# Transpose copies shared between VectorE and ScalarE, and weight loads issued in halves, in a three-pass layer on eight cores

## The chip, the cores and the metric

One Trainium2 chip, all eight of its cores, each with its own 1,024 of the 8,192 tokens; nothing is exchanged between cores. The time is the device time of the slowest core in microseconds. In the profile PE is TensorE's matmul, PEld its weight load, DVE is VectorE, ACT ScalarE, POOL GpSimd, SP SyncE; a name with a q behind it is that engine's queue. psb in the code is `ps` in the profile, trp is `tr`.

## What is computed

A macaron layer: half a feed-forward product with dequantized weights, a masked product with GELU, and the first again, each behind a layer norm and added to x.

```python
def ffn(x):                                  # D = 4096
    w = (qweight * scales + scaled_zeros).reshape(D, D)
    return einsum('bsi,oi->bso', x, w) + bias
def attn(x):
    a = einsum('ds,td->st', w1, w2) * sparse_mask
    return gelu(einsum('bds,st->bdt', x, a) + b2)
x = x + 0.5 * ffn(layernorm(x))              # pass p = 0
x = x + attn(layernorm(x))                   # pass p = 1
x = x + 0.5 * ffn(layernorm(x))              # pass p = 2
```

## The kernel before

The program has two parts. The first, up to about 1640 us, is untouched: it transposes w2, dequantizes and transposes the feed-forward weights into `wdqT`, and computes the masked product `amat`, all in bf16 in HBM.

The second part holds x of 512 tokens in SBUF (`x_sb`, four token tiles of 128, fp32) and runs twice (u = 0, 1) through the three passes (p = 0, 1, 2). A pass has two stages.

*Transpose stage.* For each token tile j: ScalarE sums x (AF.Copy with an accumulator, L467, pass 0 only; in the others VectorE has the sum from `sumcols`, L557) and sums its squares (AF.Square, L474), writing the elements to a scratch. VectorE makes mean and variance of them (L565 to L574), ScalarE takes the root (L480), VectorE the reciprocal (L580) and writes the normalized tile in bf16 to `h_tmp` (L585), which has one buffer. The PE transposes `h_tmp` in 32 blocks of 128x128 into the four PSUM buffers `trp` (L510), and VectorE copies each block into `hT` (L596). The counter `p2_tr` counts transposes, `p2_trv` copies: the PE waits ahead of transpose tg until copy tg - 4 is done (L509), and ahead of the first matmul of the pass until all 128 are done.

*Matmul stage.* For each of eight groups oc of 512 output columns: SP has loaded the weights of the group to one of two slots of `mv` (L427 for pass 1, L439 for the others, 4 MB; a load waits until the matmuls of group g - 2 are done), the PE runs over the 128-row chunks and the four tiles (L530) and adds the bias (L540), VectorE adds the result to x (L610), in pass 1 behind a GELU of ScalarE (L492). The next group waits for these evictions, since all four PSUM banks of `psb` are in use. In pass 1 only the chunks with mask entries are loaded and multiplied (5 to 8 of 32).

Every engine's work is written out by hand in the order in which its queue takes it. On ScalarE's queue the order of a stage is, for j = 0 to 3: (Copy,) Square, root; then, in pass 1, the GELUs. There is no planner.

Of the kernel before, what the change touches and what calls it, by code (L numbers as in the profile page):

```python
# [15 lines left out]
NC = 32  # L16
# [84 lines left out]
def build_nc():  # L101
# [21 lines left out]
    def sem1(name):  # L123
        return es.enter_context(nc.semaphore(name))
# [7 lines left out]
    p1_ev = sem1("p1_ev")  # L132
    p2_tr = sem1("p2_tr")
    p2_trv = sem1("p2_trv")
    p2_pe = sem1("p2_pe")
    p2_ev = sem1("p2_ev")
    p2_gl = sem1("p2_gl")
# [14 lines left out]
    p1_st = semn("p1_st", 2)  # L152
    x_ld = sem1("x_ld")
    mv_ld = semn("mv_ld", 2)
    st_out = sem1("st_out")
    td_ld = sem1("td_ld")
    td_st = sem1("td_st")
# [3 lines left out]
    with es:  # L161
# [7 lines left out]
        with nc.Block() as block:  # L169
# [218 lines left out]
            with _ES() as es_2:  # L388
# [11 lines left out]
                @block.sync  # L400
                def _(sync):
                    sync.wait_ge(p1_pe, NK)
                    sync.wait_ge(p1_ev, NK)
                    sync.wait_ge(p1_st[0], 16 * ((NK + 1) // 2))
                    sync.wait_ge(p1_st[1], 16 * (NK // 2))
                    sync.wait_ge(q_dq, 1024)
                    sync.wait_ge(q_st[0], 256)
                    sync.wait_ge(q_st[1], 256)

                    for u in range(2):  # L410
                        if u == 1:
                            sync.wait_ge(st_out, 64)
                        for j in range(NT):
                            sync.dma_start(
                                out=x_sb[:, j * D:(j + 1) * D],
                                in_=x_in[u * 512 + j * 128:
                                         u * 512 + (j + 1) * 128, :],
                            ).then_inc(x_ld, 16)
                        for p in range(3):
                            for oc in range(8):  # L420
                                g = G_base(u, p) + oc
                                if g >= 2:
                                    sync.wait_ge(p2_pe, g - 1)
                                sl = (g % 2) * NC * 512
                                if p == 1:
                                    S0, nk = ATT_SC[oc][0], len(ATT_SC[oc])
                                    sync.dma_start(  # L427
                                        out=mv[:, sl:sl + nk * 512]
                                            .rearrange("p (c t) -> p c t", t=512),
                                        in_=amat.rearrange("(c p) t -> p c t",  # L430
                                                           p=128)
                                            [:, S0:S0 + nk,
                                             oc * 512:(oc + 1) * 512],
                                    ).then_inc(mv_ld[g % 2], 16)
                                else:
                                    if (u, p, oc) == (0, 0, 0):
                                        sync.wait_ge(q_st[0], 256)
                                        sync.wait_ge(q_st[1], 256)
                                    sync.dma_start(  # L439
                                        out=mv[:, sl:sl + NC * 512]  # L440
                                            .rearrange("p (c t) -> p c t", t=512),
                                        in_=wdqT.rearrange("(c p) o -> p c o",
                                                           p=128)
                                            [:, :, oc * 512:(oc + 1) * 512],
                                    ).then_inc(mv_ld[g % 2], 16)
                        sync.wait_ge(p2_ev, (u * 3 + 3) * 32)
                        for j in range(NT):
                            sync.dma_start(
                                out=y_out[u * 512 + j * 128:
                                          u * 512 + (j + 1) * 128, :],  # L450
                                in_=x_sb[:, j * D:(j + 1) * D],
                            ).then_inc(st_out, 16)
                    sync.wait_ge(st_out, 128)

                @block.scalar
                def _(s):
                    for u in range(2):
                        for p in range(3):
                            for j in range(NT):
                                a0 = A_base(u, p, j)  # L460
                                v0 = V_base(u, p, j)
                                s.wait_ge(ac_ln, a0)
                                if p == 0:
                                    s.wait_ge(x_ld, 64 * (u + 1))
                                    if u == 1:
                                        s.wait_ge(p2_ev, 96)
                                    s.activation(sq_scr[:], x_sb[:, j * D:(j + 1) * D],  # L467
                                                 AF.Copy,
                                                 accum_out=stats[:, j:j + 1]
                                                 ).then_inc(ac_ln, 1)  # L470
                                    s.wait_ge(ac_ln, a0 + 1)
                                else:
                                    s.wait_ge(p2_ev, E_base(u, p - 1) + 29 + j)
                                s.activation(sq_scr[:], x_sb[:, j * D:(j + 1) * D],  # L474
                                             AF.Square,
                                             accum_out=stats[:, 4 + j:5 + j]
                                             ).then_inc(ac_ln, 1)
                                tvar_idx = 3 if p == 0 else 4
                                s.wait_ge(ve_ln, v0 + tvar_idx)
                                s.activation(stats[:, 16 + j:17 + j],  # L480
                                             stats[:, 4 + j:5 + j],
                                             AF.Sqrt,
                                             bias=stats[:, 12 + j:13 + j],
                                             scale=1.0 / D).then_inc(ac_ln, 1)
                            if p == 1:
                                for oc in range(8):
                                    for j in range(NT):
                                        l = oc * 4 + j
                                        s.wait_ge(p2_pe, G_base(u, 1) + oc + 1)
                                        if l >= 2:  # L490
                                            s.wait_ge(p2_ev, E_base(u, 1) + l - 1)
                                        s.activation(  # L492
                                            gel[:, (l % 2) * 512:(l % 2) * 512 + 512],
                                            psb[j][:],
                                            AF.Gelu).then_inc(p2_gl, 1)

                @block.tensor
                def _(t):
# [3 lines left out]
                    for u in range(2):  # L502
                        for p in range(3):
                            for j in range(NT):
                                t.wait_ge(ve_ln, V_base(u, p, j) + cV(p))
                                for ic in range(NC):
                                    tg = tr_base(u, p) + j * 32 + ic
                                    if tg >= 4:
                                        t.wait_ge(p2_trv, tg - 3)  # L509
                                    t.transpose(trp[tg % 4][:],  # L510
                                                h_tmp[:, ic * 128:(ic + 1) * 128],
                                                ident_bf[:]).then_inc(p2_tr, 1)
                            for oc in range(8):
                                g = G_base(u, p) + oc
                                if oc == 0:
                                    t.wait_ge(p2_trv, tr_base(u, p) + 128)
                                t.wait_ge(mv_ld[g % 2], mv_slot_done(u, p, oc))
                                t.wait_ge(p2_ev, E_base(u, p) + 4 * oc)
                                if p == 1:
                                    t.wait_ge(p2_gl, u * 32 + 4 * oc)  # L520
# [5 lines left out]
                                else:  # L526
                                    chunks = list(range(NC))
                                for ii, ic in enumerate(chunks):
                                    for j in range(NT):
                                        t.matmul(  # L530
                                            psb[j][:],
# [17 lines left out]
                def _(v):  # L549
                    for u in range(2):  # L550
                        for p in range(3):
                            for j in range(NT):
# [37 lines left out]
                                                ).then_inc(ve_ln, 1)  # L590
                                if j == 0:
                                    v.wait_ge(p2_pe, G_base(u, p))
                                for ic in range(NC):
                                    tg = tr_base(u, p) + j * 32 + ic
                                    v.wait_ge(p2_tr, tg + 1)
                                    v.tensor_copy(  # L596
# [50 lines left out]
```

## Time and profile before

| | us |
|---|---|
| median of the 2 runs | 3324.25 |
| the two runs | 3332.57 and 3315.93 |
| the profiled execution | 3334.2 |
| its span on the slowest core (core 6) | 3332.7 |
| spans of all cores | 3261.2 to 3332.7 |
| first part | up to about 1640 |

| engine | busy us | share of the span |
|---|---|---|
| PE | 2059.9 | 62% |
| PEld | 952.5 | 29% |
| DVE | 922.7 | 28% |
| ACT | 168.5 | 5% |
| POOL | 83.9 | 3% |

The profile is of one execution on its slowest core. Matmuls are pipelined, so the busy time of a row counts overlaps once, while the duration of one instruction contains them: 128 matmuls of 0.4 us follow each other faster than that. A wait is listed with what ended it.

### The profile page before, as it was taken

Reading aid. Unit: us, or ns where it says so; the run is one execution under the profiler, and the core shown is the slowest. Engines: PE = TensorE matmul, PEld = TensorE weight load, DVE = VectorE, ACT = ScalarE, POOL = GpSimd, SP = SyncE. Lnnn points to the kernel's source line nnn. Section 1 sums busy time; section 2 is a strip of 40 time slices with the busy share of each in tenths; the row PEclk is TensorE's granted clock in tenths of the full one; section 3 lists DMA queues with packets and bytes.
Section 4 is the critical chain, followed back from the end, with each engine's and each line's share of the span. In section 5 each row is a group of like instructions: output and inputs, shape, how many; then the busy total and the mean of one; then the engine's idle time right before and its main releaser. Section 6 shows DMA issues by size and latency. Waiting matters only on the chain.

```text
span 3332.7 us, 30758 instructions; the slowest of 8 cores (3261.2 to 3332.7 us)
## 1 busy us (share of the span) xinstructions
PE 2059.9 (62%) x9304; PEld 952.5 (29%) x9304; DVE 922.7 (28%) x4419; ACT 168.5 (5%) x157; POOL 83.9 (3%) x144
## 2 busy tenths in 40 slices
PE   1234334740767139644568986688944999567986
PEld 0122222320333014322233432233422334223432
DVE  1233332341666228610030014320003000423000
ACT  0000000000000000000030001200003000220000
POOL 0000000000000000000000000000000000000000
PEclk9999999865777567677769986688975989677988
DMA  9888886699799978795534321414445341142343
GB/s 134 132 133 142 145 150 150 153 189 171 123 177 175 185 131 164 146 206 120 165 112 151 102 71 35 133 51 129 124 146 157 106 147 60 35 130 65 101 134 119
DMA packets 506027, 433.39 MB, mean 130 GB/s; under 512 B 267664, under 2 KB 470192, under 8 KB 495632
## 3 DMA queue, kind: packets, MB, share of 16 engines
q1 hardware_dynamic: 213712, 255.34, 26.5%
q0 software_dynamic: 28992, 108.98, 21.8%
q10 hardware_dynamic: 263168, 67.11, 9.9%
q8 instruction: 85, 1.39, 0.2%
q14 instruction: 70, 0.57, 0.1%
HBM read 441.02 MB, written 91.10 MB: 160 GB/s over the span
## 4 chain that ended last, share of the span: by engine, by line
PE 48%; DMA 22%; another core or an unknown queue 11%; DVE 11%; issue 5%; ACT 2%; DVEq 1%; SPq 0%; ACTq 0%; POOLq 0%
PE ps L530 33%; DMA w2bT<-w2t 11%; PE pa L376 10%; DMA wdqT<-asm 7%; DVE x_sb L610 2%; DVE hT L596 2%; DVE asm L317 2%; DMA w2t<-w2bT 2%; DVE h_tmp L585 2%; DMA x_sb<-x_in 2%; PE ptr L361 1%; PE ps L540 1%; DVE w2t L277 1%; PE ptr L351 1%
## 5 line engine op out<-in xcount | busy, mean ns | idle before, releaser
L530 PE MATMUL ps<-mv,hT 128*128 128x512 bf16 x4536 | 1094.2, 407 | 141.6 <-DVE x_sb L610 136.8
L530 PEld LDWEIGHTS ps<-mv,hT 128*128 128x128 bf16 x4536 | 465.9, 103 | 768.1 <-issue 306.1
L376 PE MATMUL pa<-w2t,w1blk 128*128 128x512 bf16 x1760 | 454.4, 426 | 322.5 <-DMA w1blk<-w 271.0
L351 PE MATMUL ptr<-ident_bf,qt 128*128 128x128 bf16 x1024 | 176.3, 264 | 365.0 <-DMA qt<-w 214.9
L610 DVE SCALAR_TENSOR_TENSOR x_sb<-ps,x_sb 128x512 f32<-128x512 f32 x128 | 80.8, 687 | 1002.1 <-PE ps L540 1002.1
L376 PEld LDWEIGHTS pa<-w2t,w1blk 128*128 128x128 bf16 x1760 | 185.6, 107 | 577.1 <-issue 432.5
L510 PE MATMUL tr<-ident_bf,h_tmp 128*128 128x128 bf16 x768 | 133.8, 264 | 250.9 <-DVE h_tmp L585 239.6
L277 DVE COPY w2t<-ptr 128x128 bf16<-128x128 bf16 x1024 | 166.4, 219 | 373.7 <-DMA w2bT<-w2t 276.9
L361 PE MATMUL ptr<-ident_bf,wout 128*128 128x128 bf16 x1024 | 163.4, 238 | 165.6 <-DVE asm L317 155.5
L292 DVE TENSOR_SCALAR wout<-qt,scl_sb,zro_sb 128x128 bf16<-128x128 bf16 x1024 | 231.4, 324 | 0.4 <-issue 0.3
L351 PEld LDWEIGHTS ptr<-ident_bf,qt 128*128 128x128 bf16 x1024 | 107.0, 105 | 434.1 <-issue 407.4
L317 DVE COPY asm<-ptr 128x128 bf16<-128x128 bf16 x1024 | 166.7, 219 | 138.6 <-DMA wdqT<-asm 118.9
L304 DVE TENSOR_TENSOR aev<-pa,mkt 128x512 bf16<-128x512 f32 x55 | 38.1, 693 | 525.4 <-PE pa L376 525.4
L510 PEld LDWEIGHTS tr<-ident_bf,h_tmp 128*128 128x128 bf16 x768 | 80.2, 105 | 306.4 <-issue 285.6
L361 PEld LDWEIGHTS ptr<-ident_bf,wout 128*128 128x128 bf16 x1024 | 99.7, 100 | 234.6 <-issue 197.8
L596 DVE COPY hT<-tr 128x128 bf16<-128x128 bf16 x768 | 125.9, 220 | 33.8 <-PE tr L510 18.0
L474 ACT ACTIVATE sq_scr<-x_sb 128x4096 bf16<-128x4096 f32 x24 | 86.8, 3617 | 558.6 <-DVE x_sb L610 556.1
L610 DVE SCALAR_TENSOR_TENSOR x_sb<-gel,x_sb 128x512 f32<-128x512 f32 x64 | 41.7, 690 | 172.6 <-ACT gel L492 172.6
L467 ACT ACT_TABLE_LOAD x1 | 1.3, 1283 | 1670.4 <-DMA x_sb<-x_in 1670.4
L585 DVE TENSOR_SCALAR h_tmp<-x_sb,stats 128x4096 bf16<-128x4096 f32 x24 | 57.9, 2413 | 4.2 <-DVE stats L580 4.2
L467 ACT ACTIVATE sq_scr<-x_sb 128x4096 bf16<-128x4096 f32 x8 | 28.9, 3618 | 336.4 <-DMA x_sb<-x_in 335.3
L236 POOL DMA_DIRECT2D amat<-aev x55 | 30.2, 550 | 588.4 <-DVE aev L304 587.9
(34 smaller groups left out, 207.5 us busy)
## 6 DMA issues: line engine op xcount, KB each, us to landing
mv<-wdqT SPq DMA_DIRECT2D x32, 4096.0 KB, 18.1
w2t<-w2bT SPq DMA_DIRECT2D x14, 4096.0 KB, 47.1
w1blk<-w POOLq DMA_DIRECT2D x16, 2048.0 KB, 57.4
qt<-w POOLq DMA_DIRECT2D x32, 1024.0 KB, 15.4
w2bT<-w2t ACTq DMA_DIRECT2D x32, 1024.0 KB, 23.0
qt<-qw POOLq DMA_DIRECT2D x32, 1024.0 KB, 13.3
wdqT<-asm ACTq DMA_DIRECT2D x32, 1024.0 KB, 11.9
x_sb<-x_in SPq DMA_DIRECT2D x8, 2048.0 KB, 18.1
```

The lines of the kernel that those rows point to most:

```text
L277: v.tensor_copy(asm[:, (r % 2) * D + blk * 128: (r % 2) * D + blk * 128 + 128], ptr[b % 4][:],).then_inc(w2ev, 1)
L292: v.tensor_scalar(wout[:, sl * D + gg * 128: sl * D + gg * 128 + 128], qt[:, sl * D + gg * 128: sl * D + gg * 128 + 128], scl_sb[:, r * 32 ...
L317: v.tensor_copy(asm2[:, (r % 2) * D + blk * 128: (r % 2) * D + blk * 128 + 128], ptr[b % 4][:],).then_inc(wqev, 1)
L351: t.transpose(ptr[b % 4][:], qt[:, (r % 2) * D + blk * 128: (r % 2) * D + blk * 128 + 128], ident_bf[:]).then_inc(w2tr, 1)
L361: t.transpose(ptr[b % 4][:], wout[:, (r % 2) * D + blk * 128: (r % 2) * D + blk * 128 + 128], ident_bf[:]).then_inc(wqtr, 1)
L376: ins = t.matmul(pa[k % 2][:], w1blk[:, dc * 1024 + st * 128: dc * 1024 + st * 128 + 128], w2t[:, (qq % 2) * NC * 512 + dc * 512: (qq % 2) ...
L474: s.activation(sq_scr[:], x_sb[:, j * D:(j + 1) * D], AF.Square, accum_out=stats[:, 4 + j:5 + j]).then_inc(ac_ln, 1)
L510: t.transpose(trp[tg % 4][:], h_tmp[:, ic * 128:(ic + 1) * 128], ident_bf[:]).then_inc(p2_tr, 1)
L530: t.matmul(psb[j][:], hT[:, ic * 512 + j * 128: ic * 512 + j * 128 + 128], mv[:, sl + ii * 512:sl + ii * 512 + 512], start=(ii == 0), stop ...
L585: v.tensor_scalar(h_tmp[:], x_sb[:, j * D:(j + 1) * D], stats[:, 8 + j:9 + j], stats[:, 20 + j:21 + j], op0=ALU.subtract, op1=ALU.mult).th ...
L596: v.tensor_copy(hT[:, ic * 512 + j * 128: ic * 512 + j * 128 + 128], trp[tg % 4][:],).then_inc(p2_trv, 1)
L610: v.scalar_tensor_tensor(x_sb[:, j * D + oc * 512: j * D + oc * 512 + 512], src, 1.0, x_sb[:, j * D + oc * 512: j * D + oc * 512 + 512], o ...
```

## The change

It has two parts.

The copies of the transpose stage are shared: VectorE does the blocks with an even ic, ScalarE those with an odd one, with a counter of its own, `p2_trva`. ScalarE's 16 copies of tile j stand behind the root of tile j and ahead of the Copy or Square of tile j + 1. The PE waits on both counters, with a wait instruction each, ahead of every transpose from the fifth on and ahead of the first matmul.

Each load of `mv` is issued as two DMAs, the first half of the chunks and the rest, on counters of their own; the PE waits for the second one at the first matmul that needs it.

```diff
+                                    sync.dma_start(
+                                        out=mv[:, sl:sl + 16 * 512] ...
+                                        in_=wmv[:, 0:16, oc * 512:(oc + 1) * 512],
                                     ).then_inc(mv_ld[g % 2], 16)
+                                    sync.dma_start(
+                                        out=mv[:, sl + 16 * 512:sl + NC * 512] ...
+                                        in_=wmv[:, 16:NC, oc * 512:(oc + 1) * 512],
+                                    ).then_inc(mv_ldb[g % 2], 16)
...
@@ scalar, at the end of the loop over j
+                                for ic in range(1, NC, 2):
+                                    tg = tr_base(u, p) + j * 32 + ic
+                                    s.wait_ge(p2_tr, tg + 1)
+                                    s.copy(
+                                        hT[:, ic * 512 + j * 128:
+                                           ic * 512 + j * 128 + 128],
+                                        trp[tg % 4][:],
+                                    ).then_inc(p2_trva, 1)
@@ tensor
                                     if tg >= 4:
-                                        t.wait_ge(p2_trv, tg - 3)
+                                        t.wait_ge(p2_trv, (tg - 3 + 1) // 2)
+                                        t.wait_ge(p2_trva, (tg - 3) // 2)
...
                                 if oc == 0:
-                                    t.wait_ge(p2_trv, tr_base(u, p) + 128)
+                                    t.wait_ge(p2_trv, (tr_base(u, p) + 128) // 2)
+                                    t.wait_ge(p2_trva, (tr_base(u, p) + 128) // 2)
                                 t.wait_ge(mv_ld[g % 2], mv_slot_done(u, p, oc))
+                                half1 = ((len(ATT_SC[oc]) + 1) // 2) if p == 1 else 16
...
                                 for ii, ic in enumerate(chunks):
+                                    if ii == half1:
+                                        t.wait_ge(mv_ldb[g % 2],
+                                                  mv_slot_done(u, p, oc))
@@ vector
-                                for ic in range(NC):
+                                for ic in range(0, NC, 2):
```

The load of pass 1 (L427) is cut in the same way, (nk + 1) // 2 chunks first.

## Rows read from the trace of the kernel before

**Rows 1.** The page: chain that ended last, shares of the span by line.
```profile
PE ps L530 33%; DMA w2bT<-w2t 11%; PE pa L376 10%; DMA wdqT<-asm 7%; DVE x_sb L610 2%; DVE hT L596 2%; DVE asm L317 2%; DMA w2t<-w2bT 2%; DVE h_tmp L585 2%; DMA x_sb<-x_in 2%; PE ptr L361 1%; PE ps L540 1%; DVE w2t L277 1%; PE ptr L351 1%
```

**Rows 2.** Waits from 1640 us on: who for whom, total us, times, longest.
```profile
PE tr L510 <- DVE h_tmp L585: 239.6, 24, 69.1
...
PE ps L530 <- DVE x_sb L610: 136.8, 42, 5.1
...
PE ps L530 <- DVE hT L596: 4.8, 6, 1.1
```

**Rows 3.** Timeline, stage ahead of pass 1: start, us, engine, line, operation [idle before].
```profile
1988.70 3.62 ACT L474 ACTIVATE sq_scr<-x_sb 128x4096 bf16<-128x4096 f32 x1 [276.94 <-DVE x_sb L610]
...
1992.58 0.15 DVE L565 TENSOR_SCALAR stats<-stats 128x1 f32<-128x1 f32 x1 [2.07 <-ACT sq_scr L474]
...
1993.36 0.29 ACT L480 ACTIVATE stats<-stats 128x1 f32<-128x1 f32 x1 [0.95 <-DVE stats L574]
...
1993.80 3.62 ACT L474 ACTIVATE sq_scr<-x_sb 128x4096 bf16<-128x4096 f32 x1
...
1996.76 5.88 PE L510 MATMUL tr<-ident_bf,h_tmp 128*128 128x128 bf16 x32 [8.97 <-DVE h_tmp L585]
1997.14 5.67 DVE L596 COPY hT<-tr 128x128 bf16<-128x128 bf16 x31 [0.63 <-PE tr L510]
...
1997.48 0.50 PEld L510 LDWEIGHTS tr<-ident_bf,h_tmp 128*128 128x128 bf16 x4 [0.25 <-issue]
1998.22 0.52 PEld L510 LDWEIGHTS tr<-ident_bf,h_tmp 128*128 128x128 bf16 x4 [0.24 <-issue]
...
2025.76 0.29 ACT L480 ACTIVATE stats<-stats 128x1 f32<-128x1 f32 x1 [6.72 <-DVE stats L574]
...
2029.16 5.87 PE L510 MATMUL tr<-ident_bf,h_tmp 128*128 128x128 bf16 x32 [4.68 <-DVE h_tmp L585]
...
2035.83 7.50 PE L530 MATMUL ps<-mv,hT 128*128 128x512 bf16 x24 [0.79 <-DVE hT L596]
```

**Rows 4.** Timeline, stage ahead of pass 0, first token half.
```profile
1671.70 3.62 ACT L467 ACTIVATE sq_scr<-x_sb 128x4096 bf16<-128x4096 f32 x1
...
1675.51 3.62 ACT L474 ACTIVATE sq_scr<-x_sb 128x4096 bf16<-128x4096 f32 x1
...
1679.32 0.15 DVE L565 TENSOR_SCALAR stats<-stats 128x1 f32<-128x1 f32 x1 [39.80 <-ACT sq_scr L474]
...
1680.09 0.29 ACT L480 ACTIVATE stats<-stats 128x1 f32<-128x1 f32 x1 [0.88 <-DVE stats L574]
...
1711.47 0.29 ACT L480 ACTIVATE stats<-stats 128x1 f32<-128x1 f32 x1 [2.47 <-DVE stats L574]
```

**Rows 5.** Chain of waits inside one tile's copies: start, us, what.
```profile
1997.88 0.09 DVE hT L596
...
1998.02 0.23 DVE hT L596
```

**Rows 6.** Wait instructions at L509: ns min/median/max, first and last start.
```profile
L509 PEldq EVENT_SEMAPHORE  x764: 51/51/51, 1684.0 to 3035.5; - x191
```

**Rows 7.** Groups by line from 1640 us on: busy us, mean ns | idle before.
```profile
L474 ACT ACTIVATE sq_scr<-x_sb 128x4096 bf16<-128x4096 f32 x24 | 86.8, 3617 | 558.6 <-DVE x_sb L610 556.1
...
L492 ACT ACTIVATE gel<-ps 128x512 f32<-128x512 f32 x64 | 36.5, 596 | 156.0 <-PE ps L540 149.2 <-DVE x_sb L610 6.5
...
L480 ACT ACTIVATE stats<-stats 128x1 f32<-128x1 f32 x24 | 7.1, 295 | 98.5 <-DVE stats L574 98.5
```

**Rows 8.** The loads of mv at L439: us from issue to landing.
```profile
DMA to landing us min/median/max: 14.0/18.1/56.7
```

**Rows 9.** DMA issues from 1640 to 1722 us.
```profile
mv<-wdqT SPq DMA_DIRECT2D x2, 4096.0 KB, 48.5
```

**Rows 10.** Stretches: us, busy of PE, PEld, DVE, ACT, POOL; granted clock, DMA, GB/s.
```profile
1721.40:1990.40 269.00, 246.85 (x1056) 106.08 (x1056) 20.23 (x65) 1.70 (x1) 0.00 (x0) 0.92 0.32 98
1990.40:2035.80 45.40, 22.19 (x128) 13.39 (x129) 33.41 (x154) 14.32 (x12) 0.00 (x0) 0.50 0.05 15
```

More of the change, by code:

```diff
@@ L134, in build_nc @@
     p2_trv = sem1("p2_trv")
+    p2_trva = sem1("p2_trva")
     p2_pe = sem1("p2_pe")
@@ L154, in build_nc @@
     mv_ld = semn("mv_ld", 2)
+    mv_ldb = semn("mv_ldb", 2)
     st_out = sem1("st_out")
@@ L426, in _ @@
                                     S0, nk = ATT_SC[oc][0], len(ATT_SC[oc])
+                                    h1 = (nk + 1) // 2
+                                    amv = amat.rearrange("(c p) t -> p c t", p=128)
                                     sync.dma_start(
-                                        out=mv[:, sl:sl + nk * 512]
+                                        out=mv[:, sl:sl + h1 * 512]
                                             .rearrange("p (c t) -> p c t", t=512),
[L430 to L433, printed above, removed]
+                                        in_=amv[:, S0:S0 + h1,
+                                                oc * 512:(oc + 1) * 512],
                                     ).then_inc(mv_ld[g % 2], 16)
+                                    sync.dma_start(
+                                        out=mv[:, sl + h1 * 512:sl + nk * 512]
+                                            .rearrange("p (c t) -> p c t", t=512),
+                                        in_=amv[:, S0 + h1:S0 + nk,
+                                                oc * 512:(oc + 1) * 512],
+                                    ).then_inc(mv_ldb[g % 2], 16)
                                 else:
@@ L438, in _ @@
                                         sync.wait_ge(q_st[1], 256)
+                                    wmv = wdqT.rearrange("(c p) o -> p c o", p=128)
                                     sync.dma_start(
-                                        out=mv[:, sl:sl + NC * 512]
+                                        out=mv[:, sl:sl + 16 * 512]
                                             .rearrange("p (c t) -> p c t", t=512),
-                                        in_=wdqT.rearrange("(c p) o -> p c o",
-                                                           p=128)
-                                            [:, :, oc * 512:(oc + 1) * 512],
+                                        in_=wmv[:, 0:16,
+                                                oc * 512:(oc + 1) * 512],
                                     ).then_inc(mv_ld[g % 2], 16)
+                                    sync.dma_start(
+                                        out=mv[:, sl + 16 * 512:sl + NC * 512]
+                                            .rearrange("p (c t) -> p c t", t=512),
+                                        in_=wmv[:, 16:NC,
+                                                oc * 512:(oc + 1) * 512],
+                                    ).then_inc(mv_ldb[g % 2], 16)
                         sync.wait_ge(p2_ev, (u * 3 + 3) * 32)
```

## The prediction

> **What bounds the kernel now.** I read the page first, then the table of waits from 1640 us on (the stage that the diff touches), then the timeline of single transpose stages, then the chain of waits inside one. The chain of the page puts a third of the span on the matmuls of L530 and next to nothing on a wait of theirs for data [rows 1]. From 1640 us on the PE's waits are for h_tmp, 239.6 us, once for each of the 24 token tiles, for the evictions at L610, 136.8 us, and for hT, 4.8 us, at the end of the six transpose stages [rows 2]; the view has no wait of the PE for a DMA. So the loads of mv are hidden already, and what can change is the six stages between the passes, four tiles each.
>
> One tile goes like this [rows 3]. ScalarE takes the square sum of tile 0 (start 1988.70), VectorE goes on with the statistics at 1992.58, ScalarE's square root starts at 1993.36, the first transpose, behind h_tmp, at 1996.76, the first copy 0.38 us later. What matters most is the row at 1993.80: as soon as the root of tile 0 is issued, ScalarE computes the square sum of tile 1, all of it under h_tmp and the first transposes of tile 0. So the square costs the path nothing from the second tile on: root to root is (2025.76 - 1993.36) / 3 = 10.80 us. In pass 0 a Copy for the sum (1671.70) and the Square (1675.51) are both hidden that way, and root to root is (1711.47 - 1680.09) / 3 = 10.46 us [rows 4]. Of these 10.8 us the transposes hold 5.88 - 0.26 = 5.62 us from the first start to the last.
>
> What paces them? The weight loads come in bursts of four, 1997.48 and 1998.22, 0.74 us apart, with a pause inside each period [rows 3]. Four is the number of trp buffers. The period is a round trip: transpose start to copy start 0.38 us, copy start (1997.14) to the next transpose on that buffer (its weight load is at 1997.48) some 0.37 us. VectorE isn't full in it: the chain has two neighbouring copies 0.14 us apart [rows 5], so four need 0.56 of the 0.74 us. The ring of buffers is bound by latency, not by VectorE's rate.
>
> **The change part by part.**
>
> *Half of the copies to ScalarE: the gain.* VectorE loses 16 of 32 copies per tile. Since a round trip paces the ring, that alone gives nothing: buffers 0 and 2 keep their 0.74 us. Buffers 1 and 3 get ScalarE's. The trace has no ScalarE copy of 128x128. Two rows bracket it: 596 ns for 512 columns out of PSUM, 3617 ns for 4096; the line through them is 0.843 ns a column plus 164 ns, an estimate of 0.27 us at 128 columns. One column takes 295 ns, but with a bias operand [rows 7]. The bounds are VectorE's own time, about 0.22 us, and the 512-column 0.60 us; I take 0.27, since the length is near the short end. Round trip: 0.37 + 0.27 + 0.15 (0.37 less a copy of 0.22) = 0.79 us. The Trainium skill ("ScalarE: Activation LUTs", What ACT_TABLE_LOAD costs) gives 186 ns + 0.833 ns a column without pointer operands, an estimate of 293 ns here. By that page the ring would be 0.02 us longer and the total about 4 us more; no run so far shows the copy itself.
>
> *The second wait ahead of each transpose.* Each wait is an instruction of the PE queue of 51 ns [rows 6]. A burst of four weight loads takes 0.50 us, (0.50 - 0.10) / 3 = 0.13 us apart; with another wait 0.18 us, so four take 0.72 us, as long as the round trip. Both limits together: I take 0.80 us a period. First to last transpose is then 7 x 0.80 + 3 x 0.18 = 6.14 us, not 5.62. Even if the ring were free, the PE's queue would give 31 x 0.18 = 5.6 us, today's time. So this part costs 0.5 us a tile, and can't well gain.
>
> *What the copies displace on ScalarE.* This is the main term. ScalarE's queue now holds, tile by tile: (Copy,) Square, root, 16 copies. The Square of tile j+1 stands behind the last copy of tile j. Root to root, for passes 1 and 2: root over h_tmp to the first transpose 3.40, transposes 6.14, last transpose to the end of its copy 0.37 + 0.27 = 0.64, Square to statistics 1992.58 - 1988.70 = 3.88, statistics to root 0.78. The sum is 14.84 us against 10.80: +4.04 us. Pass 0 adds the Copy, 3.81 us, and there Square to statistics is 3.81 and statistics to root 0.77 [rows 4]: 18.57 against 10.46, +8.11 us. Three such intervals stand in each stage, since tile 0's square was always exposed. Four stages of passes 1 and 2: 12 x 4.04 = 48.5 us. Two of pass 0: 6 x 8.11 = 48.7 us. The other stages of each kind repeat these rows.
>
> *Ends of the six stages.* First transpose of tile 3 to first matmul was 2035.83 - 2029.16 = 6.67 us [rows 3]; now 6.14 + 0.64 + 0.47 (as before, what lies behind the last copy) = 7.25. Six times 0.6 is 3.5 us.
>
> *Who waits behind ScalarE.* VectorE's statistics of the next tile, so h_tmp, so the PE, and nothing covers them: no matmul can run before hT is whole. The queue of SP only gains slack: the weight loads of the next two groups are issued before the stage. VectorE has half of its waits left, and ScalarE's new ones, one ahead of each copy, stand in its queue as VectorE's do; they lie in the round trip taken.
>
> *The split loads of mv.* Same bytes, two issues instead of one, two waits. A load lands 14.0 to 56.7 us after its issue, median 18.1 [rows 8]. The first two, behind the load of x, take 48.5 us [rows 9] and are there some 20 us before the first matmul; the PE waits for none. An earlier first half frees nobody. The 48 new waits in the middle of matmul streams are at most 48 x 0.051 = 2.4 us, and the PE's queue, ahead of its matmuls, hides them: zero. If the cover were gone, it is these 2.4 us.
>
> *Clock.* In the transpose stage the granted clock is 0.50, the 1.2 GHz level, from the eviction to the first matmuls, against 0.92 in the matmuls before [rows 10]. A longer pause finds the PE at the lower level already, and the matmuls behind it start from there today too: zero.
>
> Sum: 48.5 + 48.7 + 3.5 = 101 us. Against the profiled execution's 3334.2 us that is 3435; its time is 10 above the median of the two runs, 3324.25, and against that it is 3425 us, 3.0% slower.
>
> **The rivals.**
>
> *Forecast, ScalarE's square sums exposed: 3425 us.* For it speaks the order in ScalarE's rows: the Square starts 0.44 us after the root, never ahead of it, while ScalarE idles 6.5 us before roots. The queue takes nothing out of turn [rows 3]. The Trainium skill ("PSUM — Partial Sum Buffer", Engine vs sequencer instructions) says that ScalarE's and VectorE's queues are strictly first in, first out; the rows agree.
>
> *A costlier copy.* If ScalarE's copy with its latency is nearer the 0.60 us of 512 columns, the period is 0.37 + 0.60 + 0.15 = 1.12 us. That is 24 x (7 x 0.32 + 0.33) = 62 us more: 3487 us. Half of it is at 3455. Against it: the slope between 512 and 4096 columns is nearly that of one column a cycle, so few columns can't cost as much.
>
> *The other side: two engines do drain the ring faster.* Place: the four trp buffers. If the period is set by the copying after all, and the second wait hides in the queue, transposes would follow at 0.13 us: 4.0 us a tile, not 6.14, and 24 x 2.14 = 51 us come back: 3374 us, within 2%. It decides from a period of about 0.60 us on, since 24 x 7 x 0.20 = 34 us brings the loss under 2%. The Trainium skill ("TensorEngine Tiling (Array Packing)", PSUM Bottleneck) advises to use both engines to empty PSUM when that is the bottleneck, which is this rival's rule. Against it: the pause in each period that no busy VectorE explains, and 0.14 us between copies.
>
> *The squares stay hidden.* If ScalarE's sums did not surface, only ring and ends would be left, 24 x 0.55 = 13 us: 3337 us, no change. It needs an instruction to pass another in the queue; nothing shows that.
>
> *Faster.* Only a late load of mv could give this, and there is none in the waits.
>
> **How the numbers follow.** Forecast 80%, costlier copy (from 3455 up) 8%, faster ring 8%, squares hidden 2%, faster 2%. A copy of 0.22 us makes the period 0.74: 24 x 0.5 = 11 us less, 3414; the two runs lie 8 us to either side of the median, and another 10 may hide in overlaps of the last copy with the Square (18 times up to 0.2 us is 4 us, 6 stage ends). That gives a low of 3395. Up, half of the costlier copy and the runs' spread give 3470. About 2% is what a measurement of this kernel tells from no change; 2% slower is 3391. Faster 0.02, same 0.11, slower 0.87.
>
> **What the profile after would show.** Root to root near 14.8 us in passes 1 and 2 and 18.6 us in pass 0; a Square that starts after the sixteenth copy; VectorE idle before its statistics, released by the Square, for some 18 tiles more; transposes 6.1 us a tile with bursts 0.8 us apart; copies at L596 halved to 384, ScalarE's at 0.27 us; still no DMA among the PE's waits. I am wrong if the bursts come closer than 0.6 us, if the Square runs under the transposes, or if ScalarE's copies take over 0.4 us.

## The result, and the profile after

| | us |
|---|---|
| median before (10 runs) | 3331.68 |
| median after (11 runs) | 3481.53 |
| ratio | 1.043, 95% interval 1.039 to 1.047 |
| forecast | 3425, range 3395 to 3470 |

The ratio is of the undisturbed executions alone (9 of 12 after, with the profiled one), since in some executions the cores of a die run at a lower granted clock and take longer; the medians are over all. The change costs 4.3%, by that ratio some 143 us. The forecast had the sign and the place right, but only 101 us; the time lies above the range.

The first rows to read are the waits of the second part on the slowest core (core 5): who for whom, total us, times, longest.

```profile
PEld tr L533 <- issue: 360.6, 137, 69.2
PE tr L533 <- DVE h_tmp L613: 333.1, 24, 68.8
...
DVE stats L593 <- ACT sq_scr L488: 208.2, 24, 61.8
...
ACT hT L502 <- PE tr L533: 170.1, 377, 4.1
...
PE ps L558 <- DVE x_sb L638: 136.7, 42, 5.1
...
DVE hT L624 <- PE tr L533: 110.9, 380, 0.9
```

Three things are in them. The PE waits for h_tmp 333.1 us, 24 times, where it was 239.6 [rows 2]. VectorE's statistics now wait for ScalarE's squares in every one of the 24 tiles. And both engines that copy wait for the PE, 377 and 380 times of 384 each: neither paces the transposes. There is still no wait of the PE for a DMA, and the evictions (136.7) are as before.

The timeline of one tile ahead of pass 1 (start, us, engine, line), to be laid beside [rows 3]:

```profile
2061.71 0.29 ACT L494 ACTIVATE stats<-stats 128x1 f32<-128x1 f32 x1 [0.95 <-DVE stats L602]
...
2065.19 1.74 PEld L533 LDWEIGHTS tr<-ident_bf,h_tmp 128*128 128x128 bf16 x8 [9.54 <-issue]
...
2065.81 0.27 ACT L502 COPY hT<-tr 128x128 bf16<-128x128 bf16 x1 [3.80 <-PE tr L533]
2066.28 0.27 ACT L502 COPY hT<-tr 128x128 bf16<-128x128 bf16 x1 [0.21 <-PE tr L533]
...
2073.26 0.27 ACT L502 COPY hT<-tr 128x128 bf16<-128x128 bf16 x1 [0.24 <-PE tr L533]
2073.42 3.62 ACT L488 ACTIVATE sq_scr<-x_sb 128x4096 bf16<-128x4096 f32 x1
...
2078.08 0.29 ACT L494 ACTIVATE stats<-stats 128x1 f32<-128x1 f32 x1 [0.95 <-DVE stats L602]
```

The Square of tile 1 starts behind the last copy of tile 0, at 2073.42; before, it started 0.44 us after the root [rows 3]. Root to root is 2078.08 - 2061.71 = 16.37 us, not 10.8. And the weight loads no longer come in bursts of four with a pause: eight stand in one row of 1.74 us, (1.74 - 0.10) / 7 = 0.234 us apart. Over all 24 tiles the mean from first to last transpose is 7.49 us (7.2 to 7.9), where before it is 5.78 (5.6 to 6.1). ScalarE's copies follow at 0.47 us, which is two transposes, with 0.2 us idle between them. The PE's transposes themselves are now the chain. It reads, for the tile of 2113.85 (start, us, what):

```profile
2113.85 0.96 PE tr L533 x4
2114.81 0.01 issue
2114.81 5.44 PE tr L533 x23
2120.26 0.05 issue
2120.31 1.21 PE tr L533 x5
```

A copy of ScalarE takes 266 ns (groups by line; busy us, mean ns | idle before), against VectorE's 225:

```profile
L502 ACT COPY hT<-tr 128x128 bf16<-128x128 bf16 x384 | 101.7, 266 | 170.3 <-PE tr L533 170.1
L624 DVE COPY hT<-tr 128x128 bf16<-128x128 bf16 x384 | 86.0, 225 | 110.9 <-PE tr L533 110.9
```

### The profile page after: what moved, and what is told of

Read it like the earlier page. It is cut to its first block, busy times and chain, and to the rows that moved or that the text cites. A ratio compares the mean times of both kernels' runs of the same rounds, so it can differ in the third digit from the quotient of the medians.

```text
span 3503.7 us, 31624 instructions; the slowest of 8 cores (3408.2 to 3503.7 us)
## 1 busy us (share of the span) xinstructions
PE 2122.1 (61%) x9304; PEld 956.2 (27%) x9304; DVE 883.9 (25%) x4035; ACT 268.5 (8%) x541; POOL 83.6 (2%) x144
## 4 chain that ended last, share of the span: by engine, by line
PE 51%; DMA 20%; another core or an unknown queue 12%; DVE 8%; ACT 4%; issue 4%; DVEq 0%; SPq 0%; ACTq 0%; POOLq 0%
PE ps L558 31%; DMA w2bT<-w2t 11%; PE pa L378 10%; DMA wdqT<-asm 5%; PE tr L533 5%; ACT sq_scr L488 3%; DVE x_sb L638 2%; PE ptr L363 2%; DMA w2t<-w2bT 2%; DVE h_tmp L613 2%; DMA x_sb<-x_in 2%; DVE asm L319 2%; PE ps L568 1%; DVE w2t L279 1%
## 5 line engine op out<-in xcount | busy, mean ns | idle before, releaser
L558 PE MATMUL ps<-mv,hT 128*128 128x512 bf16 x4536 | 1099.5, 409 | 141.7 <-DVE x_sb L638 136.7
L533 PE MATMUL tr<-ident_bf,h_tmp 128*128 128x128 bf16 x768 | 182.3, 265 | 336.9 <-DVE h_tmp L613 333.1
L488 ACT ACTIVATE sq_scr<-x_sb 128x4096 bf16<-128x4096 f32 x24 | 86.8, 3617 | 540.4 <-DVE x_sb L638 539.6
L502 ACT COPY hT<-tr 128x128 bf16<-128x128 bf16 x384 | 101.7, 266 | 170.3 <-PE tr L533 170.1
L624 DVE COPY hT<-tr 128x128 bf16<-128x128 bf16 x384 | 86.0, 225 | 110.9 <-PE tr L533 110.9
```

The costliest lines, as they stand in the source:

```text
L488: s.activation(sq_scr[:], x_sb[:, j * D:(j + 1) * D], AF.Square, accum_out=stats[:, 4 + j:5 + j]).then_inc(ac_ln, 1)
L502: s.copy(hT[:, ic * 512 + j * 128: ic * 512 + j * 128 + 128], trp[tg % 4][:],).then_inc(p2_trva, 1)
L533: t.transpose(trp[tg % 4][:], h_tmp[:, ic * 128:(ic + 1) * 128], ident_bf[:]).then_inc(p2_tr, 1)
L558: t.matmul(psb[j][:], hT[:, ic * 512 + j * 128: ic * 512 + j * 128 + 128], mv[:, sl + ii * 512:sl + ii * 512 + 512], start=(ii == 0), stop ...
```

## How the runs are measured

The part ahead of 1640 us is the same in all kernels but varies by tens of us from core to core (x is asked for between 1595.9 and 1643.3 us in the execution of before, 1606.3 to 1677.1 in that of after). A ratio of whole times has an interval of half a per cent or more. So each run is also measured inside its profile, on its slowest core, from ScalarE's first root to the end. This is cut in two: the 18 intervals from root to root inside the six transpose stages, and all the rest, which has the last tile of each stage, the matmuls and the loads of x.

| kernel | 18 intervals, us | rest, us | sum | against before |
|---|---|---|---|---|
| before | 192.6 | 1460.0 | 1652.6 | |
| after | 314.7 | 1472.7 | 1787.4 | +134.8 |
| e1_one_wait | 284.2 | 1465.8 | 1750.0 | +97.4 |
| e2_extra_wait | 225.1 | 1469.6 | 1694.7 | +42.1 |
| e3_unsplit | 314.1 | 1478.5 | 1792.6 | +140.0 |
| e4_late_sums | 285.3 | 1463.9 | 1749.2 | +96.6 |
| e5_hoisted_sums | 216.7 | 1456.5 | 1673.2 | +20.6 |
| e6_batched | 155.3 | 1433.9 | 1589.2 | -63.4 |
| e7_batched_shared | 150.1 | 1446.4 | 1596.5 | -56.1 |
| e8_batched_waits | 165.3 | 1425.0 | 1590.3 | -62.3 |

The rest differs by 20 us and more within one execution: over the eight cores of before it is 1439 to 1461 us, of after 1452 to 1504 (from the last root of pass 0 to the first of pass 1, the same matmuls take 274 to 289 us). The intervals repeat within about 1 us, from core to core (314.5 to 314.9 in after) and between two kernels with the same transpose stage (314.7 and 314.1). So the column of the intervals carries the argument, and the last column is good to some 20 us. The median over the eight cores of the second part gives nearly the same picture: after +143 us against before, e1_one_wait +100, e2_extra_wait +39, e4_late_sums +103, e6_batched -62.

## The experiments

My theory after the result: the displaced sums cost what the forecast said, and the second wait ahead of each transpose costs three times as much, since it fills the PE's queue. The rival: ScalarE's copy sets the pace.

### e1_one_wait

```diff
-                                        t.wait_ge(p2_trv, (tg - 3 + 1) // 2)
-                                        t.wait_ge(p2_trva, (tg - 3) // 2)
+                                        if tg % 2 == 0:
+                                            t.wait_ge(p2_trv, (tg - 2) // 2)
+                                        else:
+                                            t.wait_ge(p2_trva, (tg - 3) // 2)
```

Transpose tg needs copy tg - 4, which is on the engine of its own parity, so one wait is enough.

> The changed kernel with one wait ahead of each transpose instead of two: an even transpose waits on VectorE's counter, an odd one on ScalarE's. Theory (the second wait instruction paces the transposes, about 0.1 us each in the PE's queue): the transposes go back from 0.233 us each to about 0.20, or 5.9 us a tile instead of 7.35, 24 x 1.4 = 34 us less than the changed kernel, ratio to the kernel before about 1.032. Rival (ScalarE's copy, 0.27 us and its latency, sets the pace): nothing moves, 1.043.

Measured: ratio 1.0255 (1.016 to 1.035). The timeline of the PE, two tiles ahead of pass 1:

```profile
2030.22 6.09 PE L535 MATMUL tr<-ident_bf,h_tmp 128*128 128x128 bf16 x32 [8.31 <-DVE h_tmp L615]
2044.62 6.05 PE L535 MATMUL tr<-ident_bf,h_tmp 128*128 128x128 bf16 x32 [8.31 <-DVE h_tmp L615]
```

The weight loads of the second of these tiles, from the PEld timeline:

```profile
2044.59 0.48 PEld L535 LDWEIGHTS tr<-ident_bf,h_tmp 128*128 128x128 bf16 x4 [8.47 <-issue]
2045.33 0.55 PEld L535 LDWEIGHTS tr<-ident_bf,h_tmp 128*128 128x128 bf16 x4 [0.26 <-issue]
2046.07 0.57 PEld L535 LDWEIGHTS tr<-ident_bf,h_tmp 128*128 128x128 bf16 x4 [0.19 <-issue]
```

The bursts of four are back, 0.74 us apart as before the change, and 32 transposes take 6.1 us, not 7.7. ScalarE's copies are the same (265 ns). So the rival falls: the second wait set the pace. And with one wait the transposes are no faster than with all copies on VectorE (5.9 us, [rows 3]), although VectorE has half as many: its rate was not the limit, and the ring's round trip is what both kernels have in common. The intervals are 30.5 us shorter than those of after, against 34 expected for the whole.

### e2_extra_wait

```diff
                                         t.wait_ge(p2_trv, tg - 3)
+                                        t.wait_ge(ms, 2)
```

The kernel before, with a wait on a counter that is long past 2.

> The kernel before, all copies on VectorE, with a second wait ahead of each transpose, on a counter that has long been reached. Theory (a second wait costs about 0.1 us of the PE's queue): 0.233 us a transpose, 24 x 1.7 = 41 us more, ratio 1.012. Rival, as the prediction had it (51 ns, hidden in the round trip of the four buffers): ratio 1.000 to 1.002.

Measured: ratio 1.010 (1.005 to 1.015), +42.1 us inside the profile. Pass 1's transposes, VectorE doing all copies:

```profile
1985.94 7.78 PE L511 MATMUL tr<-ident_bf,h_tmp 128*128 128x128 bf16 x32 [9.10 <-DVE h_tmp L586]
1998.73 7.61 PE L511 MATMUL tr<-ident_bf,h_tmp 128*128 128x128 bf16 x32 [5.01 <-DVE h_tmp L586]
```

(7.61 - 0.26) / 31 = 0.237 us a transpose. Over the 24 tiles the mean from first to last transpose is 7.50 us, as in after (7.49). A wait that never blocks costs all of what the changed kernel lost in its transposes, with no sharing at all.

### e3_unsplit

The changed kernel with each load of `mv` in one DMA again, L427 and L439 as before, and without `mv_ldb`.

> The changed kernel with the loads of mv in one DMA each, as before. Theory (the split is free): as the changed kernel, 1.043. Rival (two issues or the wait in the middle of a stream cost something, or give something back): 0.3% or more away from it.

Measured: ratio 1.044 (1.034 to 1.054); the intervals are 314.1 us against 314.7, the whole second part 5 us longer, within its spread. No effect of the split shows; the ratio alone resolves 1%, and what speaks against a smaller one is that the PE has no wait for a DMA in either kernel.

### e4_late_sums

```diff
                                 s.wait_ge(ac_ln, a0)
+                                if j > 0:
+                                    s.wait_ge(p2_trv, tr_base(u, p) + j * 32)
```

The kernel before; ScalarE's sums of tile j wait until VectorE has copied tile j - 1.

> The kernel before, all copies on VectorE, but ScalarE's sums of tile j + 1 wait for the last copy of tile j. Theory (the exposed sums are the main term): root to root 14.4 us in passes 1 and 2 and 18.1 in pass 0, 12 x 3.6 + 6 x 7.65 = 89 us more, ratio 1.027. Rival (the sums are partly hidden and the slower ring carries the loss): under 1.015.

Measured: ratio 1.030 (1.021 to 1.039), +96.6 us inside the profile, +92.7 of it in the 18 intervals. ScalarE's rows ahead of pass 1:

```profile
2033.57 0.29 ACT L482 ACTIVATE stats<-stats 128x1 f32<-128x1 f32 x1 [0.94 <-DVE stats L576]
...
2043.65 3.62 ACT L476 ACTIVATE sq_scr<-x_sb 128x4096 bf16<-128x4096 f32 x1 [9.79 <-DVE hT L598]
...
2048.59 0.29 ACT L482 ACTIVATE stats<-stats 128x1 f32<-128x1 f32 x1 [1.22 <-DVE stats L576]
```

This is the changed kernel's order with nothing shared. It gives what e1_one_wait gives (+97.4): of sharing with one wait, all the loss is the place of the sums. And late sums with the extra wait come to 96.6 + 42.1 = 138.7 us, against 134.8 and 140.0 for after and e3_unsplit; in the intervals alone 92.7 + 32.5 = 125.2 us, against 122.1 and 121.5. The two causes are the whole of it, within 4 us where the measure is sharp.

### e5_hoisted_sums

Shared copies, one wait, and on ScalarE:

```diff
+                            sums(0)
                             for j in range(NT):
                                 ...                      # root of tile j
+                                if j < NT - 1:
+                                    sums(j + 1)          # (Copy,) Square
                                 for ic in range(1, NC, 2):
                                     ...                  # copies of tile j
```

> Shared copies and one wait ahead of each transpose as in e1_one_wait, but ScalarE takes the sums of tile j + 1 ahead of its copies of tile j. Theory (the displaced sums are the loss): in passes 1 and 2 the Square ends some 4.2 us behind the root, 0.4 us after the first copy is due, so root to root 11.1 us; in pass 0 Copy and Square hold the copies back until 8.1 us behind the root, so 15.1 us. 12 x 0.3 + 6 x 4.6 = 31 us more than the kernel before, ratio 1.010 against 1.0255 of e1_one_wait. Rival (the sharing itself is what costs): still over 1.02.

Measured: ratio 1.012 (1.005 to 1.020). In passes 1 and 2 root to root is back at the level of before (32.3 to 32.8 us for three, as in [rows 3]: 32.4). In pass 0 it is 14.4 us, since Copy and Square hold up ScalarE's copies, and these the ring:

```profile
1696.99 0.26 PE L539 MATMUL tr<-ident_bf,h_tmp 128*128 128x128 bf16 x1 [0.16 <-DVE hT L630]
...
1700.82 0.41 ACT L506 COPY hT<-tr 128x128 bf16<-128x128 bf16 x2
1701.20 5.12 PE L539 MATMUL tr<-ident_bf,h_tmp 128*128 128x128 bf16 x27 [3.95 <-ACT hT L506]
```

The PE stops after five transposes, 3.95 us, for a copy that stands behind a Square. Taken right, the sharing does no harm in passes 1 and 2; it brings nothing either.

### e6_batched

If the round trip is the limit, it should be made once for four transposes. The kernel before, with each `trp` of a whole bank, four transposes side by side in it, and one copy of 512 columns:

```diff
+                                    n = tg // 4
+                                    if ic % 4 == 0 and n >= 4:
+                                        t.wait_ge(p2_trv, n - 3)
+                                    t.transpose(trp[n % 4][:, (ic % 4) * 128:(ic % 4) * 128 + 128],
...
-                                for ic in range(NC):
+                                for ic in range(0, NC, 4):
                                     tg = tr_base(u, p) + j * 32 + ic
-                                    v.wait_ge(p2_tr, tg + 1)
+                                    v.wait_ge(p2_tr, tg + 4)
```

> The kernel before with trp buffers of a whole bank each: four transposes fill one, one wait ahead of the four, and VectorE copies 512 columns at once, 8 copies a tile instead of 32. Theory (the round trip of the ring paces the transposes, not VectorE's rate): first transpose to last copy's end 5.0 us instead of 6.2, 24 x 1.2 = 29 us less, ratio 0.991. Rival (VectorE's rate was the limit: the same columns take the same time): 0.998 or more.

Measured: ratio 0.981 (0.975 to 0.987), more than either theory gave. It beats both kernels. A tile ahead of pass 1:

```profile
2012.13 3.57 PE L511 MATMUL tr<-ident_bf,h_tmp 128*128 128x128 bf16 x32 [4.88 <-DVE h_tmp L587]
...
2012.83 3.41 DVE L598 COPY hT<-tr 128x512 bf16<-128x512 bf16 x8 [0.94 <-PE tr L511]
```

The transposes run back to back, (3.57 - 0.26) / 31 = 0.107 us each, 128 columns at the 1.2 GHz level; from first transpose to the last copy's end it is 4.1 us, not 6.4 (means over the 24 tiles). I had sized the copy at four times 0.14 us, 0.56; it takes 0.424 us (groups by line):

```profile
L598 DVE COPY hT<-tr 128x512 bf16<-128x512 bf16 x192 | 80.5, 424 | 23.6 <-PE tr L511 23.3
```

So VectorE keeps up, and in the transposes the PE is the limit. In pass 0 the next limit shows already: ScalarE's rows are Copy, Square, root without a pause but 0.88 us ahead of the root, and root to root is 1693.16 - 1684.33 = 8.83 us, which is what the two sums and the statistics take:

```profile
1684.77 3.62 ACT L467 ACTIVATE sq_scr<-x_sb 128x4096 bf16<-128x4096 f32 x1
1688.29 0.19 ACT L467 ACTIVATION_READ_ACCUMULATOR sq_scr<-x_sb 128x1 f32 x1
1688.57 3.62 ACT L474 ACTIVATE sq_scr<-x_sb 128x4096 bf16<-128x4096 f32 x1
1692.09 0.19 ACT L474 ACTIVATION_READ_ACCUMULATOR sq_scr<-x_sb 128x1 f32 x1
1693.16 0.29 ACT L480 ACTIVATE stats<-stats 128x1 f32<-128x1 f32 x1 [0.88 <-DVE stats L576]
```

The intervals are 37.3 us shorter, 2.1 each; for 24 tiles that is 50 us of the 63. Some 8 us of what is left are in the six first groups of matmuls, as in that of pass 0: the stretch view (us, busy of five engines, granted clock, DMA, GB/s) of e6_batched:

```profile
1718.70:1746.60 27.90, 27.83 (x129) 12.58 (x130) 0.00 (x0) 0.00 (x0) 0.00 (x0) 1.00 0.00 1
```

And the same view and group of the kernel before:

```profile
1721.40:1751.60 30.20, 30.17 (x129) 13.09 (x130) 0.00 (x0) 0.00 (x0) 0.00 (x0) 0.92 0.00 1
```

### e7_batched_shared

e6_batched with every second copy of 512 columns on ScalarE in passes 1 and 2, behind the sums of the next tile.

> As e6_batched, and in passes 1 and 2 every second copy of 512 columns is ScalarE's, behind the sums of the next tile, with one wait ahead of four transposes. Theory (sharing pays once the ring, the waits and the order on ScalarE do not cost): the PE's own rate is the limit, 4.7 us from first transpose to last copy in passes 1 and 2, 16 x 0.3 = 5 us less than e6_batched, ratio 0.989. Rival (it adds nothing, or ScalarE's sums come late): 0.991 or more.

Measured: ratio 0.983 (0.975 to 0.990), no different from e6_batched. The intervals are 5.2 us shorter, as expected, and the rest 12.5 us longer, which is within its spread. A copy of ScalarE takes 587 ns here, VectorE's 425. With the transposes at 0.107 us each, sharing has nothing left to gain but the tail of each tile.

### e8_batched_waits

```diff
+                                    if ic % 4 != 0:
+                                        t.wait_ge(ms, 2)
```

> As e6_batched, with a wait on a counter long reached ahead of the three transposes of each four that had none: one wait for every transpose, none of them blocking. It shows what one wait costs where no ring covers it: none is 0.107 us a transpose at the lower clock, two are 0.233. Theory (each wait costs the same, about 0.06 us): 0.17 us a transpose. Rival (only a second wait in a row is dear): 0.13 us or less.

Measured: one execution, 3269.3 us, so there is no ratio; the reading rests on its profile. The transposes, pass 1:

```profile
1989.39 4.27 PE L513 MATMUL tr<-ident_bf,h_tmp 128*128 128x128 bf16 x32 [9.34 <-DVE h_tmp L589]
```

(4.27 - 0.26) / 31 = 0.129 us a transpose. So with no, one and two waits ahead of each it is 0.107, 0.129 and 0.234 to 0.237 us. The first wait adds 0.02 us, the second 0.105. The forecast of 0.17 us fails, the rival's holds.

Yet the prices in the queue may well be equal. The starts of the wait rows show it: in after the second wait of a pair starts 0.106 us behind the first, and the next pair 0.126 us behind that (medians of 764 pairs); here the waits are 0.126 us apart. So one more wait takes 0.106 us of the PE's queue, and a transpose with its weight load only about 0.126 - 0.106 = 0.02. With one wait the queue then needs 0.126 us, and the 0.107 us that the transpose itself takes on the engine hides nearly all of it; with two it needs 0.232. That is an estimate that fits the three measured points; a run with three waits, which should give 0.34 us, was not made.

This run also separates the ring from the waits. Like before, it has one wait ahead of each transpose, and only the handover is larger: the mean from first to last transpose is 4.08 us against 5.78, and the intervals are 27.3 us shorter than those of before. Of the 37.3 us of e6_batched, the other 10 are the waits.

## Why the prediction was off, point by point

*What bounds the stage: right.* The ring's round trip, not VectorE's rate, paced the transposes: e1_one_wait with half the copies on VectorE has the same 0.74 us, and e6_batched, which keeps all of them there, is the one that gains.

*The displaced sums: right.* The forecast gave 4.04 us an interval in passes 1 and 2 and 8.11 in pass 0, of which 0.5 was the ring, so 3.5 and 7.6 for the sums. e4_late_sums, which has nothing else, shows (44.1 - 32.4) / 3 = 3.9 us in the stage ahead of pass 1 and (54.8 - 31.4) / 3 = 7.8 us ahead of pass 0. That is 92.7 us in the 18 intervals where the forecast's terms give 88. The rows at 1671.70 and 1675.51 that it named as hidden are those of tile 0, which are exposed; root to root of 10.46 us shows the hiding all the same.

*ScalarE's copy: right.* 0.27 us was taken from a line through two longer rows, 0.266 was measured. The estimate from the Trainium skill ("ScalarE: Activation LUTs", What ACT_TABLE_LOAD costs) was 293 ns, 10% over; the page's figure is for an ACTIVATE, and the row here is a COPY.

*The second wait: this step failed.* The forecast said "with another wait 0.18 us, so four take 0.72 us, as long as the round trip", and from it 6.14 us from first to last transpose. It added the 51 ns of the wait's own row to the spacing of weight loads inside a burst. Measured is 0.234 us, so four take 0.94 us, longer than the round trip, and a tile's transposes 7.49 us. Some 1.35 us more than forecast in each of 24 tiles is 32 us, nearly all of the gap between the 101 us forecast and the 134.8 in the second part; in the 18 intervals, where the measure is sharp, it is 24 of the 25 us by which 122.1 exceeds the 97.2 forecast. e2_extra_wait measures the whole price of the second wait at 42 us, where the forecast had 0.5 x 24 = 12.

*The price stood in the trace of before.* The duration of a wait's row is not what a wait takes of the queue; the distance to the next row is. The trace of before has no second wait ahead of most transposes, but it has pairs: ahead of a tile's first transpose L505 and L509 follow each other, and in 23 of 24 tiles they start 0.105 to 0.111 us apart. Ahead of the first matmul of a pass three waits or more stand in a row (wait instructions by line from 1721 to 1722 us: ns min/median/max, first and last start):

```profile
L516 PEldq EVENT_SEMAPHORE  x1: 51/51/51, 1721.1 to 1721.1; - x1
L517 PEldq EVENT_SEMAPHORE  x1: 51/51/51, 1721.2 to 1721.2; - x1
L518 PEldq EVENT_SEMAPHORE  x1: 51/51/51, 1721.3 to 1721.3; - x1
```

Each row lasts 51 ns, and they start 0.106 us apart (1721.109, 1721.215 and 1721.321). Adding 0.106 instead of 0.05 to the forecast's own 0.13 us gives 0.236 us a transpose, against 0.234 to 0.237 measured. A tile's transposes would have been 31 x 0.236 = 7.32 us, not 6.14, and the sum 101 + 24 x 1.18 = 129 us.

*The bounds: too narrow for the same reason.* Upward the range held a costlier copy and the spread of runs, not a costlier wait. Even without the pairs the price could have been bounded: not 0.05 us but, say, the whole 0.13 us again, which would have given 31 x 0.26 = 8.1 us a tile and an upper end near 3470 + 24 x 1.9 = 3516.

*The split loads: right* as far as the runs resolve it, nothing (e3_unsplit), for the reason given: the PE never waited for one.

*The clock: right for this change.* The stretch view of after gives 0.50 in the stage and 0.91 in the matmuls of the pass ahead of it, where [rows 10] has 0.50 and 0.92. The first groups of matmuls behind the stages took 29.5 to 30.5 us for 128 and 6.9 to 7.0 for 24, against 29.1 to 30.1 and 7.4 to 7.5 before.

*The rivals.* The costlier copy and the faster ring did not occur. The 8 us between the 143 of the ratio and the 134.8 of the second part lie within the ratio's interval, 130 to 158 us, and by the median of the eight cores the second part is 143 us longer too.

## What to carry to other kernels

Before work is moved to an idle engine, read what that engine's idle time hides: a queue is taken in order, and the half-empty ScalarE was preparing the next tile just then. When a producer and its consumers hand over small buffers, look for pauses in the producer's bursts: they say that the round trip is the limit, and then fewer and larger handovers help (here four transposes a bank), while a second consumer does not. A counter more may cost more than it brings: count the wait instructions in the queue of the engine that sets the pace, and choose the counters so that one is enough. And take the price of an instruction in a queue from the distance between the starts of two rows, not from the duration of one.

## What the runs showed of the hardware

- Waits that never block, ahead of a 128x128 transpose at the 1.2 GHz level: none 0.107 us a transpose, one 0.129, two 0.234 to 0.237, although each wait's own row says 51 ns. Two waits in a row start 0.106 us apart. That the first is cheap because the transpose's own 0.107 us hides it is an estimate from these rows, not tested by itself.
- A copy out of PSUM in bf16: VectorE 0.22 us for 128 columns and 0.424 for 512; ScalarE 0.266 and 0.587.
- In e6_batched, four of the six first groups behind the back-to-back transposes took 27.79 us for 128 matmuls (three of them) or 5.34 for 24, at a granted clock of 1.00; the other two took 29.4 and 7.0. The same groups in before took 29.1 to 30.1 and 7.4 to 7.5. In e7_batched_shared, with the same dense transposes, one group took 27.79 us, behind a pause of 0.89 us, and another behind the same pause 29.7; the four behind 1.14 to 1.18 us took 29.5, 29.6, 7.3 and 7.4. In e8_batched_waits, with pauses of 0.89 to 0.99 us, three of the four first groups of 128 took 27.79 us too, the fourth 29.2. The pause alone does not decide it; what does is open.
